# Mixing modes in four 32x32 strips of TensorE's array, and row modes with x1 as the stationary operand

**Trace summary.** One profiled execution on the slowest core, in us unless ns is written; L12 is line 12 of the kernel. 1 busy time (PEld: TensorE's weight loads), 2 busy tenths in 40 slices (PEclk: granted clock), 3 DMA queues, 4 the chain that ended last, 5 costly groups with the idle time before them and its releaser, 6 DMA issues. The chain is left out here.

```text
span 746.8 us, 21827 instructions
## 1 busy us (share of the span) xinstructions
PE 665.7 (89%) x7603; PEld 562.8 (75%) x7603; DVE 546.1 (73%) x1354; ACT 466.3 (62%) x1110; POOL 246.6 (33%) x440
## 2 busy tenths in 40 slices
PE   6988899999999999999999999759999999888850
PEld 3677788778887787787887888559998888677740
DVE  5666788788788888888888855489996666555540
ACT  4864646656777878877877767346665665444430
POOL 0000321321322422421431431555551555444540
PEclk9998999999999999999999999969999999999995
DMA  9499698755555555465465423100000999999999
GB/s 248 105 249 250 172 226 188 220 156 149 150 155 146 152 160 150 140 167 147 135 169 154 138 82 85 39 4 4 4 4 2 189 206 206 206 206 206 206 206 168
DMA packets 161096, 111.11 MB, mean 149 GB/s; under 512 B 5001, under 2 KB 144393, under 8 KB 161033
## 3 DMA queue, kind: packets, MB, share of 16 engines
q1 hardware_dynamic: 143625, 76.70, 38.9%
q0 software_dynamic: 17408, 33.56, 24.8%
HBM read 43.13 MB, written 67.11 MB: 148 GB/s over the span
## 5 line engine op out<-in xcount | busy, mean ns | idle before, releaser
L724 ACT ACTIVATE arena<-bank,bias_x,rstd_x 128x128 f32<-128x128 f32 x512 | 192.5, 458 | 64.8 <-PE bank L539 61.5
L539 PE MATMUL bank<-arena 128*128 128x128 f32 x1024 | 139.6, 280 | 0.9 <-ACT arena L709 0.9
L553 PE MATMUL bank<-arena 128*128 128x128 f32 x1024 | 137.0, 277 | 1.9 <-DVE arena L955 1.0
L553 PEld LDWEIGHTS bank<-arena 128*128 128x128 f32 x1024 | 126.1, 194 | 2.6 <-DVE arena L955 1.5
L539 PEld LDWEIGHTS bank<-arena 128*128 128x128 f32 x1024 | 126.1, 194 | 1.4 <-ACT arena L709 1.0
L955 DVE TENSOR_TENSOR arena<-arena,bank 128x512 f32<-128x512 f32 x128 | 87.0, 680 | 42.7 <-PE bank L553 41.9
L879 DVE BATCH_NORM_STATS2 stat_x<-arena 128x6 f32<-128x256 f32 x256 | 95.6, 417 | 30.8 <-DMA arena<-in_x_dram 30.7
L677 PE MATMUL bank<-wall,t 128*64 128x256 f16 x1536 | 96.1, 275 | 15.7 <-DVE wall L1053 15.7
L472 POOL DMA_DIRECT2D out_dram<-wall x64 | 77.1, 1205 | 87.5 <-DVE wall L1059 81.6
L360 POOL TENSOR_TENSOR mstage<-mstage,dc 32x1 f32<-32x1 f32 x15 | 2.7, 179 | 300.9 <-ACT mstage L765 300.9
L960 DVE BATCH_NORM_STATS2 stat<-arena 128x6 f32<-128x256 f32 x256 | 98.0, 424 | 4.4
(11 more groups left out here) (106 smaller groups left out, 882.6 us busy)
## 6 DMA issues: line engine op xcount, KB each, us to landing
arena<-in_x_dram SPq DMA_DIRECT2D x64, 512.0 KB, 4.4
out_dram<-arena SPq DMA_DIRECT2D x128, 256.0 KB, 2.5
out_dram<-wall POOLq DMA_DIRECT2D x64, 512.0 KB, 18.8
wall<-in_w_real_dram SPq DMA_DIRECT2D x16, 256.0 KB, 6.2
wall<-in_w_imag_dram SPq DMA_DIRECT2D x16, 256.0 KB, 6.7
arena<-in_tables_band_dram SPq DMA_DIRECT2D x1, 711.0 KB, 4.3
t<-in_tables_dram SPq DMA_DIRECT2D x1, 256.0 KB, 6.1
t<-in_tables_dram SPq DMA_DIRECT2D x1, 176.0 KB, 2.3
```

The lines of the kernel that those rows point to most:

```text
L539: mm = pe.matmul(ps_1[j % 2][:, q * P:(q + 1) * P], xs[:, e, c, :], tband[:, 0, c, :], start=True, stop=True)
L553: mm = pe.matmul(ps_2[k][:, q * W:(q + 1) * W], v[:, k, q, :], tband[:, 1, Q * jk + q, :], start=True, stop=True)
L724: ac = act.activation(v[:, j % 2, q, :], ps_1[j % 2][:, q * P:(q + 1) * P], ACT.Identity, bias=bias_x[:, e, c:c + 1], scale=rstd_x[:, e, c ...
```

**Starting point.**

- time, median of 3: 744.58 us
- the profiled execution's own time: 748.43 us
- its span: 746.8 us
- granted TensorE clock, mean: 0.968
- TensorE products / weight loads busy: 665.7 us (89%) / 562.8 us (75%)
- VectorE / ScalarE / GpSimd busy: 546.1 (73%) / 466.3 (62%) / 246.6 us (33%)

**Computes.**

```python
x = x + _L0_conv_ref(_gn(x), L0_conv_weight)          # x: 16 x 32 x 128 x 128, 9x9 depthwise, edge padding
x = x + _L1_conv_ref(_gn(x), weight_real, weight_imag)

def _L1_conv_ref(x, weight_real, weight_imag):
    x_ft = jnp.fft.rfft2(x, norm='ortho')
    x_crop = x_ft[:, :, :32, :32]
    w = (weight_real + 1j * weight_imag).astype(jnp.complex64)   # 32 x 32 channels x 32 x 32 modes
    out_modes = jnp.einsum('bixy,ioxy->boxy', x_crop, w)
    out_ft = jnp.zeros((16, 32, 128, 65), dtype=jnp.complex64)
    out_ft = out_ft.at[:, :, :32, :32].set(out_modes)
    return jnp.fft.irfft2(out_ft, s=(128, 128), norm='ortho')
```

**Patch.**

- The row modes: each channel's x1 (128x128) is now the stationary operand and the table with 64 columns moves, four products a step. The result already lies as needed; the transposes, the tile `turnable` and its ScalarE copy are gone.
- The mixes: each 128x128 operand with its blocks is replaced by four 32x32 ones, each on its own 32 partitions of rows and of output. The terms with r = 0 read the table of modes directly, those with r = 1 a crossed copy (`xcross`) that GpSimd writes, two instructions a mix. A mix has 192 products instead of 48.
- The output of the mixes, `o16`, is laid out so that a turn's stationary operand is contiguous; the tables `hh` and `turned` follow the new order.
- Waits for the stores of x1 and for the statistics, ahead of the mixes, are gone on ScalarE and VectorE.

```diff
-        xdiag = take([2, 2, KYC, 3, KQ, B], F16)
-        o16 = take([2, 2, MODES, C], F16)
         omode = take([C, G, 2 * KQ, B], F16)
+        xcross = take([4, 2, KYC, 2, B], F16)
+        take([4, Q, W])
+        o16 = take([2, C, 2, MODES], F16)
...
-            def fill(g, k):
-                m = NK * g + k
-                wait(pool, s_mx, m - 1)
-                for q in (2, 3):
-                    mine = slice(q * C, (q + 1) * C)
-                    src = modes[mine, g, k, :, :, 1, :].rearrange("p t y b -> p (t y) b")
-                    dst = xdiag[mine, k % 2, :, :, 0, q, :].rearrange("p t y b -> p (t y) b")
-                    pool.tensor_tensor(dst, src, minus[mine, :].unsqueeze(2).broadcast_to([C, 2 * KYC, B]),
-                                       ALU.mult).then_inc(s_xp, 1)
+            def cross(g, k):
+                wait(pool, s_mx, NK * g + k - 3)
+                src = modes[:, g, k, :, :, :, :].rearrange("p t y r b -> p (t y) r b")
+                dst = xcross[:, k, :, :, :, :].rearrange("p t y r b -> p (t y) r b")
+                for r, factor in enumerate((minus, plus)):
+                    pool.tensor_tensor(dst[:, :, r, :], src[:, :, 1 - r, :],
+                                       factor[:, :].unsqueeze(2).broadcast_to([P, 2 * KYC, B]), ALU.mult).then_inc(s_xp, 1)
...
-                    for a in range(2):
-                        mm = pe.matmul(ps_f1[k][a * 2 * MODES:(a + 1) * 2 * MODES, 0:2 * W], fh,
-                                       x1[:, (j - FL) % 4, 2 * a:2 * a + 2, :].rearrange("p q w -> p (q w)"), start=True, stop=True)
+                    for q in range(Q):
+                        mm = pe.matmul(ps_f1[k][:, q * 2 * MODES:(q + 1) * 2 * MODES], x1[:, (j - FL) % 4, q, :], fh,
+                                       start=True, stop=True)
                     mm.then_inc(s_f1, 1)
-                if exists(s - FL - 1, NSTEP):
-                    k = (j - FL - 1) % 2
-                    pe.wait_ge(s_fe, s - FL)
-                    for i in range(2):
-                        mm = pe.transpose(ps_f1[k][:, (2 + i) * P:(3 + i) * P], turnable[:, i, :], ident32)
-                    mm.then_inc(s_ft, 1)
...
             def mix(g, k):
                 m = NK * g + k
-                pe.wait_ge(s_xv, 5 * m + 5)
+                wait(pe, s_ol, m - 3)
                 pe.wait_ge(s_xp, 2 * m + 2)
-                pe.wait_ge(s_xa, m + 1)
-                wait(pe, s_ol, m - 3)
                 for y in range(KYC):
-                    terms = [(xp, wp, t) for xp, wp in ((0, 0), (1, 0), (0, 1)) for t in range(2)]
-                    for i, (xp, wp, t) in enumerate(terms):
-                        lhs = xdiag[:, k % 2, xp, y, 1 - t:3 - t, :, :].rearrange("p r q b -> p (r q b)")
-                        mm = pe.matmul(ps_mix[k][:, y * C:(y + 1) * C], lhs,
-                                       wpairs[:, :, wp, t, g * MODES + k * KYC + y, :],
-                                       start=i == 0, stop=i == len(terms) - 1)
+                    terms = [(xp, wp, r) for xp, wp in ((0, 0), (1, 0), (0, 1)) for r in range(2)]
+                    for i, (xp, wp, r) in enumerate(terms):
+                        for q in range(KQ):
+                            mine = slice(q * C, (q + 1) * C)
+                            lhs = xcross[mine, k, xp, y, :, :] if r else modes[mine, g, k, xp, y, :, :]
+                            mm = pe.matmul(ps_mix[k][mine, y * C:(y + 1) * C], lhs.rearrange("p r b -> p (r b)"),
+                                           wpairs[mine, :, wp, r, g * MODES + k * KYC + y, :],
+                                           start=i == 0, stop=i == len(terms) - 1)
                 mm.then_inc(s_mx, 1)
...
-                    lhs = o16[:, g % 2, :, :, 4 * i + a].rearrange("p t y -> p (t y)")
+                    lhs = o16[:, g % 2, 4 * i + a, :, :].rearrange("p t y -> p (t y)")
...
-                act.copy(o16[:, g % 2, 0, k * KYC:(k + 1) * KYC, :].rearrange("p y o -> p (y o)"),
-                         ps_mix[k][:, 0:KYC * C]).then_inc(s_oh, 1)
+                act.copy(o16[:, g % 2, :, 0, k * KYC:(k + 1) * KYC],
+                         ps_mix[k][:, 0:KYC * C].rearrange("p (y n) -> p n y", y=KYC)).then_inc(s_oh, 1)
...
-                    act.copy(turnable[:, :, :].rearrange("p i w -> p (i w)"), ps_f1[(j - FL) % 2][:, 0:2 * W]).then_inc(s_fe, 1)
```

More of the change, by code:

```diff
@@ L56, in constants @@
     fw = np.concatenate([cos, -sin, sin, cos], 1)
-    hh = np.stack([cos[:, order], -sin[:, order]], 2).reshape(P, 2 * MODES).T
+    hh = np.stack([cos[:, order], -sin[:, order]], 3).reshape(P, 2 * MODES).T
     hinv = np.zeros((2, 2 * MODES, RO, 2, P // RO))
@@ L81, in constants @@
     lows = [(t - h).astype(np.float16) for t, h in zip(tables, highs)]
-    turned = np.zeros((P, P))
-    turned[P // 2:, :P // 2] = np.eye(P // 2)
-    turned[:P // 2, P // 2:] = -np.eye(P // 2)
+    turned = np.kron(np.eye(KQ), np.kron([[0, -1], [1, 0]], np.eye(B)))
     c16 = np.concatenate([np.eye(P), turned] + highs + lows, 1).astype(np.float16)
@@ L217, in build @@
         squared = sb("squared", [P, P])
-        turnable = sb("turnable", [P, 2, W])
         mean_x = sb("mean_x", [P, 2, C])
@@ L230, in build @@
         minus = sb("minus", [P, 1], F16)
+        plus = sb("plus", [P, 1], F16)
         scale_1 = sb("scale_1", [P, 1])
@@ L270, in build @@
         s_f1 = sem("row_modes")
-        s_fe = sem("row_modes_out")
-        s_ft = sem("row_modes_turned")
         s_a = sem("row_modes_placed")
@@ L282, in build @@
         s_wt = sem("weight_max_product")
-        s_d0 = sem("xdiag_zeroed")
         s_z0 = sem("zeros_set")
-        s_xv = sem("xdiag_by_dve")
-        s_xp = sem("xdiag_by_pool")
+        s_xp = sem("crossed_modes")
         s_wh = sem("w16_high")
         s_wl = sem("w16_low")
-        s_xa = sem("xdiag_by_act")
         s_mx = sem("mixed")
@@ L435, in _ @@
             pool.memset(minus[:, :], -1.0).then_inc(s_z0, 1)
+            pool.memset(plus[:, :], 1.0).then_inc(s_z0, 1)
             pool.memset(zeros[:, :], 0.0).then_inc(s_z0, 1)
-            pool.wait_ge(s_z0, 2)
+            pool.wait_ge(s_z0, 3)
             with pool.Fori(0, B - 1) as b:
                 split(pool, b)
-            pool.wait_ge(s_x1, NQ * (B - 1))
-            pool.memset(xdiag.rearrange("p k t y r q b -> p (k t y r q b)"), 0.0).then_inc(s_d0, 1)
-            pool.wait_ge(s_d0, 1)
             pool.wait_ge(s_ml, G * B)
-            def fill(g, k):
-                m = NK * g + k
-                wait(pool, s_mx, m - 1)
-                for q in (2, 3):
-                    mine = slice(q * C, (q + 1) * C)
-                    src = modes[mine, g, k, :, :, 1, :].rearrange("p t y b -> p (t y) b")
-                    dst = xdiag[mine, k % 2, :, :, 0, q, :].rearrange("p t y b -> p (t y) b")
-                    pool.tensor_tensor(dst, src, minus[mine, :].unsqueeze(2).broadcast_to([C, 2 * KYC, B]),
-                                       ALU.mult).then_inc(s_xp, 1)
+            def cross(g, k):
[5 more added lines that the diff above has]
+                                       factor[:, :].unsqueeze(2).broadcast_to([P, 2 * KYC, B]), ALU.mult).then_inc(s_xp, 1)
             for k in range(NK):
-                fill(0, k)
+                cross(0, k)
             with pool.Fori(1, G) as g:
                 for k in range(NK):
-                    fill(g, k)
+                    cross(g, k)
             for i in range(4):
@@ L614, in _ @@
             pe.wait_ge(s_tab16, 16)
+            pe.wait_ge(s_wl, 4 * NCH + 1)
+            pe.wait_ge(s_ml, G * B)
             def mix(g, k):
                 m = NK * g + k
-                pe.wait_ge(s_xv, 5 * m + 5)
+                wait(pe, s_ol, m - 3)
                 pe.wait_ge(s_xp, 2 * m + 2)
-                pe.wait_ge(s_xa, m + 1)
-                wait(pe, s_ol, m - 3)
                 for y in range(KYC):
-                    terms = [(xp, wp, t) for xp, wp in ((0, 0), (1, 0), (0, 1)) for t in range(2)]
-                    for i, (xp, wp, t) in enumerate(terms):
-                        lhs = xdiag[:, k % 2, xp, y, 1 - t:3 - t, :, :].rearrange("p r q b -> p (r q b)")
-                        mm = pe.matmul(ps_mix[k][:, y * C:(y + 1) * C], lhs,
-                                       wpairs[:, :, wp, t, g * MODES + k * KYC + y, :],
-                                       start=i == 0, stop=i == len(terms) - 1)
+                    terms = [(xp, wp, r) for xp, wp in ((0, 0), (1, 0), (0, 1)) for r in range(2)]
[6 more added lines that the diff above has]
+                                           start=i == 0, stop=i == len(terms) - 1)
                 mm.then_inc(s_mx, 1)
@@ L736, in step @@
                     jj = (j - FL - 1) % NQ
-                    act.wait_ge(s_ft, s - FL)
+                    act.wait_ge(s_f1, s - FL)
                     if jj == 0:
                         wait(act, s_f2, 2 * (b - 1))
[L740 to L744, removed]
```

(15 more changed lines are left out.)

**Effect.** The kernel now needs 14.7% more time.

The changed kernel takes 853.16 us, the median of 4 runs (852.39 to 858.37), against 745.27 us for the kernel before in the same comparison: 1.1465 times as long, 95% interval 1.1412 to 1.1517. Its profiled execution took 852.39 us and has a span of 850.7 us.

What follows compares the result with a forecast made beforehand. TensorE was taken to set the pace in the steps and, once VectorE's fills are gone, in the mixing stage. Sum: 744.6 + 18 (steps) - 2 (drained last steps) - 2 (first fill) + 22 (mixes) = about 780 us, range 735 to 862.

Steps and rivals of the forecast that it cites:

- strips that do not overlap at all: Mixing stage: without overlap of the four strips a mix takes 5.1 us, period 5.8 us, a loss of 107 us.
- the price of a pair in the mixes: Mixing stage: 192 pairs a mix at some 13 ns each, 2.5 + 0.65 = 3.15 us a period, +22 us.
- partial overlap: Mixes: the four strips overlap only partly, some 13 ns a pair, as two instructions each must still be issued.
- x1 stationary: Row modes of the steps: four products with x1 loaded take 0.89 us against 0.75, +18 us over 128 steps.
- The turns: Mixing stage: the turns' 16 pairs fall from 1.0 to about 0.65 us, as contiguous 64-column loads are shorter.
- The fills of VectorE: Mixing stage: filling the block-diagonal operand held each mix back; without it the first fill, about 2 us, goes.
- the last stage: Output stage behind the mixes: stays as it is and merely comes later.

**Why the prediction was wrong.**

The forecast was 780 us, between 735 and 862; measured were 853.16 us against 745.27 before. The direction was right, but 35 us more were forecast and 108 us more were measured, and the reason given for them was not the one that acts. That the time still lies within the range is luck: a time so high goes with the forecast's case of strips that do not overlap at all, and they do overlap.

**The main cause.** Four times as many TensorE instructions for each mix, in straight-line code, cost more time to bring in than to run. They arrive in blocks of 256 instructions (16 KB), one per 3.7 us on average (3.3 to 4.2), 29 ns for each pair of load and product. The mixing stage grew from 2,048 to 6,656 pairs, from 16 to 52 blocks, and from 83.1 to 193.6 us, 98 us of which TensorE stood idle with nothing to wait for that the profile shows, in 51 gaps, one at every 127 or 128 products. The number that shows it: with the last 27 of the 32 mixes and their turns as the body of a hardware loop the kernel took 776.4 us, with the same instructions in a straight line 856.4 us; in the loop the 16 KB packets stop, the gaps are gone, and a unit (a mix with two turns) takes 2.93 instead of 6.06 us. The granted clock, 0.50 in the mixing stage of the changed kernel, is not the cause: in stretches of the loop that were at 0.50 too a unit took 3.0 us. Neither is a fixed price of each mix or of its changes between tile shapes: with a third of the products in each mix the kernel took 730.9 us, less than before the change, with the clock still at 0.50 for most of the stage.

**The step that failed: the price of a pair in the mixes.** The forecast took 13 ns for each of the 192 pairs of a mix, as "partial overlap" of the four strips, and so 3.15 us for a mix with its two turns and +22 us for the stage. Measured were 6.0 us and +110.5 us, 29 ns a pair. The overlap was in fact better than forecast: in the loop 192 pairs took 1.72 us, 9 ns each, and in the changed kernel at half clock 128 pairs took 1.22 us in a burst, 10 ns each. What the sum did not have was supply. The kernel before gave a hint: 64 pairs in 2.45 us need a block each 4.9 us, and the instruction queue showed 16 packets from 490 to 565 us, one per 4.7 us, so that 208 pairs at the former pace of units would have asked for one each 1.5 us. The forecast did name a unit of 5.8 us and a loss of 107 us as the case without any overlap. That the measured loss is near it is a coincidence of two numbers, 26 ns a pair for whole-array products run one after another and 29 ns for the arrival of two instructions.

On the distance of small products the Trainium skill ("TensorE: Matmul & The Clock Gate", section "The mechanism") has products on different tiles of the array start about 4 ns apart. With their loads the pairs here were 9 to 10 ns apart, about twice that and a third of the 26 ns of whole-array pairs with as many moving columns: tiles do overlap.

**The step that failed: x1 stationary.** The forecast had +0.14 us a step, +18 us in all, from 0.75 us for the old form and 0.89 us for the new. The new form was sized rightly: 0.84 us, and 0.06 us more at the group behind it. The old form was not. Its 0.75 us were read from the start of its first load to the start of the next group's first load, but the loads of a group run ahead of its products and a form with other tiles starts late: of the period of 2.74 us the two other groups take 2 x 0.89 us, so that the old form held 0.96 us. The period of a plain step went from 2.74 to 2.68 us, and with x1 stationary as the only change the kernel took 743.45 us against 745.08, a ratio of 0.998 (0.9964 to 0.9998). In place of a cost of 18 us there is a gain of one or two at most.

**The turns.** They were to fall from 1.0 to about 0.65 us through the contiguous operand. That was sized rightly for the full clock: in the loop the 16 products took 0.64 us where the granted clock was 1.00, and 1.06 us where it was 0.50; before, they took 1.11 us at 1.00. In the changed kernel, at 0.50, the mean load fell only from 205 to 167 ns, and none of it could count while the instructions set the pace.

**What held.** The fills of VectorE vanished, the mixes began earlier, and the last stage merely started later: it takes 174 us before and after. And with supply out of the way the strips did not beat the old form either, as they ran in the loop: a unit takes 2.93 us there against 2.45 us, its mix 1.72 us against the 1.27 us of the 48 whole-array products that it replaces. Of the 2.93 us 0.5 us are a wait for the single bank of that experiment; TensorE was busy for 2.44 us, as much as in a unit before (2.41 us). Whether a loop with more banks would come out ahead was not run.

**What to carry to other kernels.**

Price unrolled TensorE code by its bytes too: a load and a product are 128 bytes, and a straight line ran no faster than one block of 16 KB per 3.7 us here, so that making a pair cheaper than 29 ns gains nothing unless it stands in a loop. Gaps put down to issue, one at every 128 pairs and in the middle of a group, with an instruction queue that brings a packet for each, are the sign of it; the low clock beside them (0.50) cost 0.1 us of a unit in the loop. And the price of a group in a dense stream is read from the period of the stream less the other groups, not from the distance of two loads.

**What the runs showed of the hardware.**

- TensorE's instructions arrived in packets of 16 KB; 52 were recorded in the 200 us from 480 to 680 us, and gaps ended 3.3 to 4.2 us apart, independent of the work between (1.2 to 2.2 us) and with 127 or 128 products in each. A packet itself was short: 1.9% of 16 engines' time over 160 us, divided by 43 packets, is 1.1 us each. Between the gap ends at 544.71 and 548.44 us the one packet started between 545.6 and 546.0 us, about 1 us after TensorE had gone on and over 2 us before it went on again. Why the next does not follow sooner was not tried.
- Loops keep their instructions. The body of 27 passes in the loop run (209 pairs, 26.8 KB) was brought in once. The body of the steps was not brought in again either: in the kernel before no 16 KB packet is recorded from 300 to 420 us, and there two images, one pass, are about 430 pairs, an estimated 55 KB by the same count.
- Four 32x32 strips did overlap, and the clock hardly mattered to them: 192 loads and products took 1.72 us at a granted clock of 1.00 and 1.76 us at 0.50. The turns, 16 products with 128 moving columns, took 0.64 us at 1.00 and 1.06 us at 0.50.
